# First experts' first products and second attention's qkv: contraction over 128 rows and paired 64-row remainders, in place of two halves of 96 rows

### What does this kernel compute?

```python
h = tokens(x)                              # 32 images, 37 tokens, 192 features
h = h + L0_attn(layernorm(h))
h = h + L0_ffn(layernorm(h))
h = h + L1_attn(layernorm(h))
h = h + L1_ffn(layernorm(h))

def L0_ffn(x):                             # 8 experts, hidden 256, all of them computed
    logits = gelu(x @ w1 + b1) @ w2 + b2
    sparse = top2_of_softmax(logits)       # renormalised
    z = gelu(einsum('bsh,ehd->bsed', x, down_w) + down_b)     # first products, contraction 192
    moe_out = einsum('bseh,bse->bsh', einsum('bsed,edh->bseh', z, up_w), sparse)
    return layernorm(x + moe_out, gamma, beta)

def L1_attn(x):                            # 12 heads of 64
    w = (x @ w_qkv).reshape(b, n, 12, 64)  # contraction 192, 768 columns
    ...                                    # norms over tokens, softmax weights Pi, dots from w*w
    return heads(-(w * Pi) / (1 + dots)) @ w_out + b_out
```

### Which lines change?

The normed rows are turned as features 0 to 127 (a transpose) and features 128 to 191, which a product with the identity writes twice, to partitions 0 to 63 and 64 to 127. The 96-row halves of the weights are laid out anew in SBUF by the DMAs: rows 0 to 127 of all tiles, and rows 128 to 191 with an even tile on partitions 0 to 63 beside an odd tile on 64 to 127. The arrays in HBM keep their layout. The experts go in parts of 3, 3 and 2: all 128-row products of a part, then its 64-row products, the two of a pair in different banks. The tanh of the gates stands before the Gelus. qkv is made the same way, a group's 6 tiles spread over two banks. Bank numbers move to suit.

```diff
-NDN0 = 4
+E0_PARTS = ((0, 3), (3, 6), (6, 8))
...
-    w1 = sb("w_router0", [DH, 2, 96])
-    dn0 = sb("w_ffn0_down", [DH, T0, 2, 128])
+    w1 = sb("w_router0", [128, 2, 96])
+    dn0_a = sb("w_ffn0_down_first_128", [128, T0, 128])
+    dn0_b = sb("w_ffn0_down_last_64", [128, T0 // 2, 128])
     up0 = sb("w_ffn0_up", [128, T0, D])
-    qkv = sb("w_qkv", [DH, QJ, 2, 128])
+    qkv_a = sb("w_qkv_first_128", [128, QJ, 128])
+    qkv_b = sb("w_qkv_last_64", [128, QJ // 2, 128])
...
-    xt = [sb("turned%d" % k, [DH, 2, NT]) for k in range(FFN1)]
+    xt = [sb("turned%d" % k, [DH if k == ATT0 else 128, 2, NT]) for k in range(FFN1)]
...
-    TURN_B = {ATT0: (2, 3), FFN0: (7, 0), ATT1: (2, 3), FFN1: (4, 7)}
+    TURN_B = {ATT0: (2, 3), FFN0: (7, 0), ATT1: (3, 3), FFN1: (4, 7)}
...
-    HID0_B, OUT0_B = (3, 4, 5), (6, 7, 0, 1)
-    W_B, L_B, PI_B, O_B = (4, 5), (6, 7), (0, 1), (2, 3)
+    HID0_B, OUT0_B = (3, 5), (7, 0, 1, 2)
+    W_B, L_B, PI_B, O_B = (4, 6), (2, 3), (0, 1), (2, 3)
...
+    def in_pairs(v):
+
+        return v.rearrange("q (j s) c -> q s j c", s=2)
+
+    def w_banks(p):
+
+        return banks[:, W_B[p]:W_B[p] + 2, 0:QJ // 2 * RT].rearrange("q s (j c) -> q s j c", c=RT)
...
     def turn_pe(pe, k, p):
         pe.wait_ge(xns[p], k + 1)
         plain(pe)
+        if k != ATT0:
+            pe.transpose(bank(TURN_B[k][p], 128, RT), xn[k][:, p, 0:128], ident[0:RT, 0:RT])
+            for q in (0, 64):
+                mm = pe.matmul(banks[q:q + 64, TURN_B[k][p], RT:2 * RT], xn[k][:, p, 128:D], ident[0:RT, 0:RT],
+                               start=True, stop=True, tile_position=(0, q))
+            mm.then_inc(turned[p], 1)
+            return
         for i in range(2):
             mm = pe.transpose(bank(TURN_B[k][p], DH, RT, RT * i), xn[k][:, p, DH * i:DH * (i + 1)], ident[0:RT, 0:RT])
         mm.then_inc(turned[p], 1)
...
+    def hidden0_tile(k, t):
+
+        return bank(HID0_B[k % 2] + t % 2, n=NT, at=NT * (t // 2))
...
+    def dense_in(sp, first, last, src, s):
+
+        w = src.rearrange("q (t s n) -> q t s n", s=2, n=128)
+        sp.dma_start(first[0:DH], w[:, :, 0]).then_inc(s, 16)
+        sp.dma_start(first[DH:128], w[0:128 - DH, :, 1]).then_inc(s, 16)
+        for i in range(2):
+            sp.dma_start(last[64 * i:64 * i + 64], w[128 - DH:DH, i::2, 1]).then_inc(s, 16)
...
-            sp.dma_start(w1[:].rearrange("q s n -> q (s n)"), a["w_router0"]).then_inc(w1_in, 16)
+            router = a["w_router0"].rearrange("q (s n) -> q s n", s=2)
+            for to, r, s, r0 in ((w1[:, 0], slice(0, DH), 0, 0), (w1[:, 0], slice(DH, 128), 1, 0), (w1[:, 1], slice(0, 64), 1, 128 - DH)):
+                sp.dma_start(to[r], router[r0:r0 + r.stop - r.start, s]).then_inc(w1_in, 16)
...
-            for k in range(NDN0):
-                n = T0 // NDN0
-                sp.dma_start(dn0[:, n * k:n * (k + 1)].rearrange("q t s n -> q (t s n)"),
-                             a["w_ffn0_down"][:, 256 * n * k:256 * n * (k + 1)]).then_inc(dn0_in[k], 16)
+            dense_in(sp, dn0_a, dn0_b, a["w_ffn0_down"], dn0_in)
             sp.dma_start(up0[:].rearrange("q t n -> q (t n)"), a["w_ffn0_up"]).then_inc(up0_in, 16)
-            sp.dma_start(qkv[:].rearrange("q j s n -> q (j s n)"), a["w_qkv"]).then_inc(qkv_in, 16)
+            dense_in(sp, qkv_a, qkv_b, a["w_qkv"], qkv_in)
...
-            for t in range(T0):
-                act.wait_ge(hid0, t // 2 + 1)
-                act.activation(z[:, t], bank(HID0_B[t // 2 % 3], n=NT, at=NT * (t % 2)), ACT.Gelu,
-                               bias=pack[:, K_DB + t:K_DB + t + 1]).then_inc(act0, 1)
-                if t == GATE0_AT:
-                    act.wait_ge(gd[0], 1)
-                    act.activation(rt[:, 8, :, 0:8], rt[:, 1, :, 0:8], ACT.Tanh, scale=0.5).then_inc(ge[0], 1)
+            act.wait_ge(gd[0], 1)
+            act.activation(rt[:, 8, :, 0:8], rt[:, 1, :, 0:8], ACT.Tanh, scale=0.5).then_inc(ge[0], 1)
+            for k, (e0, e1) in enumerate(E0_PARTS):
+                act.wait_ge(hid0, k + 1)
+                for t in range(2 * (e1 - e0)):
+                    act.activation(z[:, 2 * e0 + t], hidden0_tile(k, t), ACT.Gelu,
+                                   bias=pack[:, K_DB + 2 * e0 + t:K_DB + 2 * e0 + t + 1]).then_inc(act0, 1)
...
-                act.activation(sq[:, p], tiles(W_B[p]), ACT.Square).then_inc(w_sq, 1)
-                act.activation(ws[:, p], tiles(W_B[p]), ACT.Copy).then_inc(w_out, 1)
+                act.activation(in_pairs(sq[:, p]), w_banks(p), ACT.Square).then_inc(w_sq, 1)
+                act.activation(in_pairs(ws[:, p]), w_banks(p), ACT.Copy).then_inc(w_out, 1)
...
-            pe.wait_ge(w1_in, 16)
+            pe.wait_ge(w1_in, 48)
             turned_wait(pe, FFN0)
-            product(pe, bank(R_B, 96, NT), w1, FFN0).then_inc(r_done, 1)
-
-            def hidden0(e):
-                if e % 2 == 0:
-                    pe.wait_ge(dn0_in[e // 2], 16)
-                if e >= 3:
-                    pe.wait_ge(act0, 2 * (e - 3) + 2)
-                for i in range(2):
-                    mm = product(pe, bank(HID0_B[e % 3], n=NT, at=NT * i), dn0[:, 2 * e + i], FFN0)
+            for i, q in enumerate((128, 64)):
+                mm = pe.matmul(bank(R_B, 96, NT), w1[0:q, i], xt[FFN0][0:q, i], start=(i == 0), stop=(i == 1))
+            mm.then_inc(r_done, 1)
+
+            def hidden0_first(k, half=slice(0, 2)):
+
+                e0, e1 = E0_PARTS[k]
+                if k == 2:
+                    pe.wait_ge(act0, 2 * E0_PARTS[0][1])
+                for t in range(2 * (e1 - e0))[half]:
+                    pe.matmul(hidden0_tile(k, t), dn0_a[:, 2 * e0 + t], xt[FFN0][:, 0], start=(t < 2), stop=False)
+
+            def hidden0_last(k):
+
+                e0, e1 = E0_PARTS[k]
+                n = e1 - e0
+                for t in range(2 * n):
+                    half = slice(64 * (t % 2), 64 * (t % 2) + 64)
+                    mm = pe.matmul(hidden0_tile(k, t), dn0_b[half, e0 + t // 2], xt[FFN0][half, 1], start=False, stop=(t >= 2 * n - 2))
                 mm.then_inc(hid0, 1)
-            hidden0(0)
+            pe.wait_ge(dn0_in, 64)
+            hidden0_first(0)
             pe.wait_ge(pack_in, 16)
             pe.wait_ge(r_act, 1)
             for p in range(NP):
                 mm = pe.matmul(bank(LG_B[0], RT, 8, 10 * p), r_sb[:, pair(p)], pack[0:96, K_W2:K_W2 + E0], start=True, stop=True)
             mm.then_inc(lg[0], 1)
-            for e in range(1, E0):
-                hidden0(e)
+            hidden0_first(0, slice(2, 6))
+            hidden0_last(0)
+            for k in range(1, len(E0_PARTS)):
+                hidden0_first(k, slice(0, 6))
+                hidden0_last(k)
...
-            def w(p):
+            def w_tile(p, j):
+                return bank(W_B[p] + j % 2, n=RT, at=RT * (j // 2))
+
+            def w_first(p):
+
                 pe.wait_ge(xt_out[p], ATT1 + 1)
                 for j in range(QJ):
-                    mm = product(pe, bank(W_B[p], n=RT, at=RT * j), qkv[:, j], ATT1, pair(p))
+                    pe.matmul(w_tile(p, j), qkv_a[:, j], xt[ATT1][:, 0, pair(p)], start=(j < 2), stop=False)
+
+            def w_last(p):
+
+                for j in range(QJ):
+                    half = slice(64 * (j % 2), 64 * (j % 2) + 64)
+                    mm = pe.matmul(w_tile(p, j), qkv_b[half, j // 2], xt[ATT1][half, 1, pair(p)], start=False, stop=(j >= QJ - 2))
                 mm.then_inc(w_done, 1)
...
-            pe.wait_ge(qkv_in, 16)
-            w(0)
+            pe.wait_ge(qkv_in, 64)
+            w_first(0)
+            w_last(0)
             keep_warm(pe, W_B[1], WARM["norm2"])
             turn_pe(pe, ATT1, 1)
             keep_warm(pe, W_B[1], WARM["turn2"])
             token_logits(0)
-            w(1)
+            w_first(1)
+            w_last(1)
```

More of the change, by code:

```diff
@@ L191, in body @@
     maps_in, att0_in, val_in, w1_in = sem("head_maps_in"), sem("att0_basis_in"), sem("att0_value_in"), sem("router0_in")
-    dn0_in, up0_in = [sem("ffn0_down%d_in" % k) for k in range(NDN0)], sem("ffn0_up_in")
+    dn0_in, up0_in = sem("ffn0_down_in"), sem("ffn0_up_in")
     qkv_in, wo_in, rw_in = sem("qkv_in"), sem("att1_out_in"), sem("router1_in")
@@ L317, in turned_out @@
         eng.wait_ge(turned[p], k + 1)
-        copy(xt[k][:, :, pair(p)], bank(TURN_B[k][p], DH, 2 * RT).rearrange("q (i n) -> q i n", i=2)).then_inc(xt_out[p], 1)
+        q = DH if k == ATT0 else 128
+        copy(xt[k][:, :, pair(p)], bank(TURN_B[k][p], q, 2 * RT).rearrange("q (i n) -> q i n", i=2)).then_inc(xt_out[p], 1)
     def turned_act(act, k, p):
@@ L395, in keep_warm @@
             pe.matmul(bank(b, 1), warm[:, 0:1], warm[:], start=True, stop=True)
-    GATE0_AT, GATES_TURN_AT, GATES_OUT_AT = 3, 2, 0
+    GATES_TURN_AT, GATES_OUT_AT = 2, 0
     with nc.Block() as block:
@@ L1039, in _ @@
             token_logits(0)
-            w(1)
+            w_first(1)
+            w_last(1)
             pe.wait_ge(spread_in, 16)
```

(8 more changed lines are left out.)

### What did one profiled run look like?

One profiled execution on the slowest core, in us unless ns is written; L12 is line 12 of the kernel. 1 busy time (PEld: TensorE's weight loads), 2 busy tenths in 40 slices (PEclk: granted clock), 3 DMA queues, 4 the chain that ended last, 5 costly groups with the idle time before them and its releaser, 6 DMA issues.

```text
span 103.7 us, 1876 instructions; the slowest of 8 cores (102.2 to 103.7 us)
## 1 busy us (share of the span) xinstructions
PE 97.3 (94%) x717; PEld 73.6 (71%) x717; DVE 57.0 (55%) x203; ACT 23.7 (23%) x56; POOL 10.0 (10%) x21
## 2 busy tenths in 40 slices
PE   5889999999989999999999999999999999999970
PEld 1167625886727999888684787586359999999950
DVE  5302676376761750668868516977637136969040
ACT  4000025214511666600013230700010141060100
POOL 0000053000061000002332200000300000000000
PEclk9999999999999999999999999999999999999997
DMA  2999999999999999999970000000000053000001
GB/s 46 214 211 266 231 247 266 291 351 220 215 346 213 215 252 230 239 237 265 268 299 21 6 3 0 0 6 0 3 0 0 2 175 95 0 0 0 0 0 44
DMA packets 5578, 14.20 MB, mean 137 GB/s; under 512 B 849, under 2 KB 1752, under 8 KB 5314
## 3 DMA queue, kind: packets, MB, share of 16 engines
q1 hardware_dynamic: 5470, 14.03, 53.8%
q10 hardware_dynamic: 100, 0.06, 0.2%
HBM read 13.97 MB, written 0.12 MB: 136 GB/s over the span
## 4 chain that ended last, share of the span: by engine, by line
PE 80%; DVE 9%; DMA 4%; issue 2%; POOL 1%; SPq 0%; DVEq 0%
PE banks L333 14%; PE banks L997 10%; PE banks L395 9%; PE banks L366 9%; PE banks L898 6%; PE banks L373 5%; PE banks L379 5%; DMA w_tok<-in_w_tok 4%; PE banks L1025 4%; PE banks L1018 3%; PE banks L386 2%; PE banks L915 2%; PE banks L953 2%; PE banks L935 2%; PE banks L925 1%
## 5 line engine op out<-in xcount | busy, mean ns | idle before, releaser
L395 PE MATMUL banks<-zeros_to_keep_warm 128*1 128x512 bf16 x85 | 22.9, 401 | 1.2 <-DVE zeros_to_keep_warm L549 1.2
L395 PEld LDWEIGHTS banks<-zeros_to_keep_warm 128*1 128x1 bf16 x85 | 5.9, 85 | 10.6 <-issue 2.8
L279 POOL TENSOR_TENSOR rstd<-rstd,minus_half 74x1 f32<-74x1 f32 x10 | 5.9, 588 | 63.1 <-DVE rstd L275 63.1
L997 PE MATMUL banks<-w_ffn_up,hidden 128*74 128x192 f32 x64 | 10.8, 326 | 0.0
L997 PEld LDWEIGHTS banks<-w_ffn_up,hidden 128*74 128x74 f32 x64 | 9.1, 145 | 1.4 <-issue 0.3
L366 PE MATMUL banks<-turned_parts,w_gate_up_first 128*128 128x148 f32 x72 | 9.8, 293 | 0.0
L366 PEld LDWEIGHTS banks<-turned_parts,w_gate_up_first 128*128 128x128 f32 x72 | 9.2, 190 | 0.2 <-issue 0.2
L333 PE MATMUL banks<-turned,w_ffn_down 96*128 96x148 f32 x64 | 8.5, 290 | 0.0
L333 PEld LDWEIGHTS banks<-turned,w_ffn_down 96*128 96x128 f32 x64 | 8.2, 190 | 0.0
L321 ACT ACTIVATE turned<-banks 96x148 f32<-96x148 f32 x5 | 1.5, 292 | 26.1 <-PE banks L300 26.1
L898 PE MATMUL banks<-w_tok,shared_by_attentions 128*74 128x192 f32 x24 | 6.4, 448 | 0.8 <-DMA w_tok<-in_w_tok 0.8
(11 more groups left out here) (157 smaller groups left out, 119.1 us busy)
## 6 DMA issues: line engine op xcount, KB each, us to landing
w_gate_up_first<-in_w_gate_up SPq DMA_DIRECT2D x3, 768.0 KB, 18.5
w_gate_up_last<-in_w_gate_up SPq DMA_DIRECT2D x6, 384.0 KB, 19.0
w_ffn_down<-in_w_ffn_down SPq DMA_DIRECT2D x1, 1728.0 KB, 20.3
w_ffn_down<-in_w_ffn_down SPq DMA_DIRECT2D x4, 384.0 KB, 9.6
w_ffn_up<-in_w_ffn_up SPq DMA_DIRECT2D x1, 1536.0 KB, 16.2
gates_spread<-gate_rows SPq DMA_DIRECT2D x1, 666.0 KB, 4.3
w_tok<-in_w_tok SPq DMA_DIRECT2D x2, 288.0 KB, 5.6
w_qkv<-in_w_qkv SPq DMA_DIRECT2D x1, 576.0 KB, 18.7
```

The costliest lines, as they stand in the source:

```text
L279: pool.tensor_tensor(rstd[:, s, p:p + 1], rstd[:, s, p:p + 1], mhalf[:], ALU.pow).then_inc(rs[p], 1)
L395: pe.matmul(bank(b, 1), warm[:, 0:1], warm[:], start=True, stop=True)
L997: mm = pe.matmul(bank(OUT0_B[n % 4], RT, D), z[:, 2 * e + i, pair(p)], up0[:, 2 * e + i], start=(i == 0), stop=(i == 1))
```

### How long did it take before?

| | |
|---|---|
| time, 3 runs | 106.45, 105.66, 104.93 us |
| profiled execution, its own time | 106.6 us |
| its span, slowest core (core 1) | 103.7 us (the other cores 102.2 to 103.6) |
| granted TensorE clock, mean by core | 0.994 to 1.0 |

### Faster or slower?

Run time went down by 0.61%.

The changed kernel takes 104.81 us (median of 14 runs, 104.41 to 105.23) where the kernel before, in the same session, takes 105.74 us. The ratio is 0.9939 with a 95% interval of 0.9911 to 0.9966, so it is faster by 0.65 us, 0.36 to 0.94 us. The forecast was 2.1 us.

What follows compares the result with a forecast made beforehand. TensorE was taken to bound both the first products and the second group's qkv product. 1.8 + 0.7 - 0.4 = 2.1 us saved, 105.66 to 103.5 us, 8 times in 10 between 102.5 and 105.3 us.

Steps and rivals of the forecast that it cites:

- The first products themselves: First experts' first products on TensorE: 64 records of 8.5 us become 4.2 plus 2.2 = 6.4 us, net 1.8 us saved.
- waiting for the router's Gelu: Logits come after 4 records, not 8, so TensorE waits longer before the router's product: about 0.3 us back.
- Turning: Four more records per turning, perhaps 0.15 us a turn, on the path in two or three of four turns: 0.4 us lost.
- qkv: Each group's qkv product goes from 2.83 to 2.1 us, 0.7 us saved; only the second group's shortens the chain.
- The later Gelus: ScalarE starts its Gelus some 2 us later, but the second products use them more slowly, so nothing waits.
- The small pieces: Weights in 512 B pieces land 12 us ahead of use; strongest contrary case: three times as late, kernel 109.5 us.

### Why was the prediction wrong?

The time forecast was 103.5 us; measured were 104.81 us. The direction held, and 0.65 us came of 2.1 us. The main cause is a cost that the prediction did not have: each change between products over all 128 rows and paired products over 64 rows costs TensorE 0.19 us. The new first products have six. With ten more they took 1.88 us longer, with two fewer 0.41 us less, with four fewer 0.76 us less, and with all of them over 128 rows, in the same order and banks, the gaps were not there. What TensorE does in that time no trace shows.

The terms below are parts of one measure, from the start of the second group's turning for the first experts to the last addition to `h`, which went from 69.57 to 69.02 us: 0.55 us, where the forecast had 2.1 us.

Point by point:

- **The first products themselves: 8.5 us to 6.4 us, net of a wait 1.8 us. This step failed.** The sum set 64 records over 96 rows against 32 over 128 rows (4.2 us) and 32 over paired 64 rows (2.2 us), less 0.3 us of waiting for the router's Gelu. The new rates came from stretches of the last experts, 36 records in 4.73 us and in 2.47 us, and the quotients 0.131 and 0.069 us were carried over as if nothing else stood in them. Each of those stretches has one change in it. Taken apart it is 0.125 us and 0.0625 us a record and 0.2 us a change, which a run of 36 hides and runs of 12 and 8 do not. The 64 records would take 6.0 us; with six changes (1.2 us) it is 7.2 us, not 6.4. With the router's logits (0.26 us) and the wait for its Gelu ahead of them (0.19 us) it is 40.52 - 32.86 = 7.66 us, where the kernel before had 40.79 - 32.43 = 8.36 us. The gain is 0.70 us. A second, smaller slip is in the figure for before: 8.5 us is busy time, in which the last record of a stretch is still in flight when the next stretch starts. From start to start the 64 records took 1.00 + 7.13 = 8.13 us, so 0.4 us of the forecast gain was never there.
- **The router's product was taken as unchanged.** It was four records over 96 rows, 0.55 us to the next product, and is two over 128 and two over 64 rows, 0.81 us: 0.26 us lost, with loads idle for 0.18 us in it and again behind it. These are two more of the changes.
- **Turning, 0.15 us a turn, 0.4 us in all: about right.** From the turning to the router's product it went from 0.81 to 1.05 us: 0.24 us. The second products started 0.70 - 0.26 - 0.24 = 0.20 us sooner, and VectorE's norm of the second group 0.16 us sooner (25.58 to 25.42 us from the turning). From that norm to the second group's qkv product it went from 1.79 to 1.91 us, another 0.12 us, so that 0.04 us were left there (27.37 to 27.33 us). Together the turnings cost 0.36 us.
- **qkv, 0.7 us a group, with the first group's off the path.** Which group counts was right, the size was not. The second group's stretch went from 61.27 - 58.44 = 2.83 us to 60.65 - 58.33 = 2.32 us: 0.51 us, and all of it is in the end (0.04 + 0.51 = 0.55 us). Its 128-row half took 1.49 us (forecast 1.42) and its 64-row half 0.83 us (forecast 0.7); that the missing 0.2 us are its changes of kind too is likely, but was not tested. The first group's gave nothing, as forecast: its stretch went from 2.81 to 2.29 us, yet VectorE's norm of the second group moved only by the 0.16 us above. With the qkv part alone the kernel gained 0.41 us of the 0.55 us.
- **The later Gelus cost nothing: right.** They start at 36.06 us instead of 33.63 us, and no idle time of TensorE for ScalarE appears in the stretch after, nor in the kernel with all 128-row products first, where they come later still.
- **The small pieces would land in time: right.** They were there by 24.5 us, 8 us ahead of their use where the forecast had 12. The kernel before with its weights in such pieces has ratio 1.0018 (0.9979 to 1.0056).

The Trainium skill, "TensorEngine Tiling (Array Packing)", section Key Properties, says that a change of tiling mode drains TensorE, while a change of tile does not. The traces agree on where it costs: the gap comes at 128 rows to 64 and back (0.15 us of idle loads, 0.19 us in all), not between the two halves of 64 rows and not between 96 rows and 128.

### What carries over to other kernels?

Pairing short remainders halves their time, but going into the paired products and out of them has a fixed price, here 0.19 us or three paired records each way: a part of six tiles, 24 records of 0.127 us before and 12 of 0.125 and 12 of 0.0625 us after, saves 0.80 us and gives 0.38 us back for its two changes. When a rate is taken from a stretch of another length, solve for the rate and the fixed part from two lengths, and take what it replaces from start to start too, not from busy time. And when all cores run near full load, look at the granted clock of every core after making TensorE denser: here the steps that would have brought 0.4 and 0.8 us came with a fallen clock and 9 us more.

### What did the runs show of the hardware that was not expected?

The granted clock fell to 0.81 of full, which lies between its two levels of 1.2 and 2.4 GHz, in the kernels with gaps taken out of the first products. It did so between 37 and 41 us, by the core, after TensorE had been busy without a break from 32 us, in all three kernels with fewer changes: with all 128-row products first (two changes), with the second and third part run together (four), and with the remainders over full rows (none). (The first of them had also had a spell at 0.81 on two cores, from between 4 and 7 us until between 17 and 18 us, where its program is that of the change.) In the traces the kernel before is as busy there, 4.00 of 4 us from 36 us on with its loads busy 4.00 us too, but with 96 rows, and keeps 1.00; the changed kernel, with six changes, keeps it too (length, busy time of TensorE, of its weight loads, and third from the end the granted clock):

```profile
36.00:40.00 4.00, 4.00 (x36) 3.54 (x36) 1.63 (x10) 3.03 (x11) 0.00 (x0) 1.00 1.05 239
```

Core 4 of the kernel with the second and third part run together:

```profile
38.00:39.00 1.00, 1.00 (x11) 0.75 (x8) 0.00 (x0) 1.00 (x4) 0.00 (x0) 0.84 1.06 256
39.00:40.00 1.00, 1.00 (x7) 0.84 (x6) 0.41 (x1) 1.00 (x5) 0.00 (x0) 0.81 1.14 248
```

From there it stayed low to the end. Spans of cores with the fall are 110.5 to 112.7 us, without it 100.3 to 103.1 us, over the eight executions of this kernel.

The fall is not peculiar to these kernels, only regular in them: it is in all 13 of their executions. Of the 34 of the kernel before that were timed beside them, three had two neighbouring cores at mean clocks of 0.81 to 0.88 and took 118.12 to 121.28 us. It also came in one of four with the first products pair by pair (120.18 us), one of twelve with the small pieces alone (119.88 us) and two of twelve with the qkv part alone (118.73 and 119.87 us). So the three kernels with fewer changes differ from the others in how regularly the clock falls; why it falls was not shown.

The Trainium skill, "TensorE: Matmul & The Clock Gate", section Seeing it yourself, tells of a peak-current limiter that takes a whole die to 13/16 of the clock. The figure agrees, 0.81. The unit does not: cores 0 and 1 fell while 2 and 3 of the same die kept 1.0, and in four more of the eight executions another neighbouring pair kept 1.0 while the other pair of its die fell. What sets it off was not tried further. The change as made did not meet it in its 14 runs, whose lowest mean clock of a core is 0.993; how near it stands is open.
